# A windowed-attention block on one core: first layer norm read channels-first, and inverse softmax sums sent through device memory

**Trace summary.** One profiled execution on the slowest core, in us unless ns is written; L12 is line 12 of the kernel. 1 busy time (PEld: TensorE's weight loads), 2 busy tenths in 40 slices (PEclk: granted clock), 3 DMA queues, 4 the chain that ended last, 5 costly groups with the idle time before them and its releaser, 6 DMA issues.

```text
span 3995.2 us, 128731 instructions
## 1 busy us (share of the span) xinstructions
PE 3745.4 (94%) x45177; PEld 2455.0 (61%) x45177; DVE 2342.6 (59%) x7641; ACT 2432.2 (61%) x6842; POOL 1466.9 (37%) x4039
## 2 busy tenths in 40 slices
PE   8999999999999999999999999999999999999997
PEld 6666656666666666656656666666666666566664
DVE  4655655565565665656656555655656655565564
ACT  2666656666666666666666566665666666566564
POOL 3343433333333333333433333333333334334342
PEclk9999999999999999999999999999999999999998
DMA  4111111101111111101011111111111011111110
GB/s 148 44 33 34 44 40 34 45 34 34 51 34 34 38 34 45 37 31 44 34 40 44 34 34 50 34 34 45 33 40 44 31 37 34 43 41 34 34 44 22
DMA packets 103441, 162.03 MB, mean 41 GB/s; under 512 B 14081, under 2 KB 46849, under 8 KB 102738
## 3 DMA queue, kind: packets, MB, share of 16 engines
q1 hardware_dynamic: 102738, 153.05, 11.3%
HBM read 84.31 MB, written 34.64 MB: 30 GB/s over the span
## 4 chain that ended last, share of the span: by engine, by line
PE 80%; issue 9%; DVE 6%; ACT 4%; DVEq 0%; POOL 0%; ACTq 0%; DMA 0%; POOLq 0%; SPq 0%
PE d_bank L906 15%; PE d_bank L910 12%; PE pt_bank L990 11%; PE d_bank L914 11%; PE s_bank L938 9%; PE pv_bank L1019 8%; PE d_bank L917 3%; PE d_bank L924 3%; PE d_bank L899 3%; PE pv_bank L1022 2%; ACT probs L549 2%; DVE acc L789 2%; PE pt_bank L1000 1%; PE pt_bank L998 1%; ACT h2t L527 1%
## 5 line engine op out<-in xcount | busy, mean ns | idle before, releaser
L612 ACT ACTIVATE pts<-pt_bank 128x512 f32<-128x512 f32 (+1 forms) x1024 | 595.3, 581 | 1248.6 <-PE pt_bank L990 1226.3
L906 PE MATMUL d_bank<-ht,wqkv 128*128 128x256 f32 x4160 | 1047.6, 385 | 71.2 <-ACT qt L537 69.9
L549 ACT ACTIVATE probs<-probs,negm 128x272 f32<-128x272 f32 (+1 forms) x2050 | 1035.7, 507 | 38.7 <-DVE negm L756 37.0
L482 POOL TENSOR_SCALAR_AFFINE_SELECT pts<-pts 128x256 f32<-128x256 f32 x896 | 366.0, 408 | 1874.4 <-ACT pts L612 1874.4
L906 PEld LDWEIGHTS d_bank<-ht,wqkv 128*128 128x128 f32 x4160 | 741.8, 191 | 291.6 <-issue 122.4
L738 DVE COPY_PREDICATED s_bank<-beyond,s_bank 128x512 f32<-128x512 int8 x448 | 311.8, 696 | 954.5 <-PE s_bank L938 954.1
L756 DVE CUSTOM_DVE_ANT_0 probs<-s_bank,mask_none 128x272 f32<-128x272 f32 x1664 | 684.1, 434 | 78.7 <-issue 21.8
L990 PE MATMUL pt_bank<-ident,probs 128*128 128x128 f32 x3968 | 624.2, 279 | 75.7 <-ACT probs L549 42.3
L990 PEld LDWEIGHTS pt_bank<-ident,probs 128*128 128x128 f32 x3968 | 460.5, 141 | 359.1 <-issue 295.7
L484 POOL TENSOR_SCALAR_AFFINE_SELECT pts<-pts 128x256 f32<-128x256 f32 x1024 | 433.5, 423 | 282.0 <-ACT pts L612 282.0
L910 PE MATMUL d_bank<-wqkv,ht 128*128 128x512 f32 x1032 | 524.8, 611 | 0.8
(11 more groups left out here) (100 smaller groups left out, 3800.8 us busy)
## 6 DMA issues: line engine op xcount, KB each, us to landing
xin<-in_x SPq DMA_DIRECT2D x66, 512.0 KB, 4.4
x<-in_x SPq DMA_DIRECT2D x66, 512.0 KB, 3.6
out<-x SPq DMA_DIRECT2D x66, 512.0 KB, 2.8
kw<-kw SPq DMA_DIRECT2D x64, 512.0 KB, 3.5
gab<-scr_g SPq DMA_DIRECT2D x8, 512.0 KB, 4.9
wqkv<-in_w_qkv_t SPq DMA_DIRECT2D x1, 3072.0 KB, 19.5
wo<-in_wmod SPq DMA_DIRECT2D x1, 1024.0 KB, 5.7
x<-in_wmod SPq DMA_DIRECT2D x1, 1024.0 KB, 7.8
```

The costliest lines, as they stand in the source:

```text
L482: pool.affine_select(out=pair[:, :, FAR, :], in_=pair[:, :, DIAG, :], compare_op=ALU.is_ge, fill=0.0, base=-1, pattern=[[0, 2], [-1, P]], ...
L549: act.activation(probs[:, h, lo:KEPT], probs[:, h, lo:KEPT], ACT.Exp, scale=-1.0, bias=negm[:, tile, h:h + 1], accum_out=sums[:, tile, h:h ...
L612: act.activation(pts[:, h:h + 2, lo:3, :], pt_bank[:, :].rearrange("p (a b n) -> p a b n", a=2, b=2)[:, :, lo - 1:2, :], ACT.Copy).then_in ...
L906: return pe.matmul(bk[:, gi * CH:(gi + 1) * CH], wqkv[:, k, col:col + P], ht[:, par, k, :], start=k == 0, stop=k == KD - 1)
```

**Starting point.**

| | before |
|---|---|
| median time | 3996.33 us |
| profiled execution | 3997.03 us |
| its span | 3995.2 us |
| granted TensorE clock, mean | 0.991 |
| TensorE busy (weight loads apart) | 3745.4 us, 94% |
| VectorE busy | 2342.6 us, 59% |
| ScalarE busy | 2432.2 us, 61% |
| GpSimd busy | 1466.9 us, 37% |
| DMA queue of the transfers, share of 16 engines' span | 11.3% |
| a 512 KB load of xin, issue to landing, median | 4.4 us |
| chain that ended last, by engine | PE 80%, issue 9%, DVE 6%, ACT 4% |

**Task.**

```python
sa, ca, ga, sb, cb, gb = modulation(c, wmod)     # per batch, 512 values each
h = layernorm(x) * (1 + ca) + sa
x = x + ga * (windowed_attention(h @ w_qkv.T) @ w_out.T)
h = layernorm(x) * (1 + cb) + sb
s = h @ Win + bin_                               # 64 wide
g = einsum(relu(s[..., None] * W1 + b1), W2) + b2
x = x + gb * (g @ Wout + bout)
```

**Change tried.** The host also passes x channels-first (`x_t`, chunk x 128 channels x 4 x 256 rows). The mean and the inverse deviation of the rows still come from `xin`; GpSimd puts the deviation's inverse and its product with the mean into a 128x4 tile, VectorE turns that in 32x32 blocks, SyncE writes it to device memory and reads it back spread over all partitions, and VectorE multiplies and subtracts (`Z0` to `Z3`) on `xt`. ScalarE applies the per-channel scale and shift (`M0`, `M1`). T1a, T1b and X1 are gone. The inverse sums take the same way: VectorE turns 32x32 blocks, SyncE writes and reads them back spread over 32 partitions for each head. `rrep` and its transposes are gone. The table of slots is dealt out anew.

```diff
-         ("T1a", 1, 44), ("UP", 4, 43), ("T1b", 1, 44)]
+         ("UP", 4, 43)]
-    return {0: 44, 1: 103 + (33 if i % 8 == 1 else 195), 2: 44, 3: 0}[i % 4]
+    return {0: 44, 1: 103 + (11 if i % 8 == 1 else 195), 2: 44, 3: 0}[i % 4]
 ACT_SLOTS = ...
+                     *((27 + 2 * h, f"M{h}") for h in range(2)))
 DVE_SLOTS = ...
-                     (END["OP1"] + 5, "X2"), (END["OP1"] + 7, "LN1"), (END["T2b"] + 1, "X1"),
+                     (END["OP1"] + 5, "X2"), (7, "LN1"), (10, "Y"), *((20 + j, f"Z{j}") for j in range(4)),
 POOL_SLOTS = ...
-                      (END["OP1"] + 3, "LN2"), (END["OP1"] + 8, "LN1"))
+                      (END["OP1"] + 3, "LN2"), (8, "LN1"))
...
+            def spread_inverse(s, q):
+                turned, written = sp.to_reg(s.n(QUADS, q + 1 + CREDIT_RR)), sp.to_reg(s.n(64 * QUADS, 64 * q + 64))
+                sp.wait_ge(rr_ready, turned)
+                for b in range(4):
+                    sp.dma_start(scr_r[q % 2, :, b * DH:(b + 1) * DH], rinvt[b * DH:b * DH + 8, q % 2, :]).then_inc(rr_out, 16)
+                sp.wait_ge(rr_out, written)
+                for j in range(4):
+                    row = scr_r[q % 2, :, :].rearrange("(g j) t -> j g t", j=4)[j:j + 1, :, :]
+                    sp.dma_start(rts[j * DH:(j + 1) * DH, q % 2, :, :], row.to_broadcast([DH, 2, P])).then_inc(rts_in[q % 2], 16)
...
+                sp.wait_ge(ht_ready, staged)
+                sp.dma_start(xt[:, :, :], x_t[bass.ds(ahead2, 1), :, :, :].rearrange("c p k n -> p (c k) n")).then_inc(xt_loaded, 16)
...
+                spread_inverse(s, 0)
...
+                sp.wait_ge(scaled, turned)
+                for b in range(4):
+                    sp.dma_start(scr_s[:, b * DH:(b + 1) * DH], scale2t[b * DH:b * DH + 4, :]).then_inc(scale_out, 16)
+                sp.wait_ge(scale_out, chained)
+                row = scr_s.rearrange("v p -> (v p)").rearrange("(o n) -> o n", o=1)
+                sp.dma_start(spread[:, :, :].rearrange("p v n -> p (v n)"), row.to_broadcast([P, 2 * CH])).then_inc(spread_in, 16)
+                spread_inverse(s, 1)
                 sp.wait_ge(add_done, summed)
...
+                spread_inverse(s, 2)
+                spread_inverse(s, 3)
...
+            def deviations(s):
+                wait_apart(pool, (ln_pool, norm_val((s, 2), LN_POOL, LN_POOL)))
+                pool.tensor_copy(scale2[:, 0:2], rs[:, 6, :])
+                pool.tensor_tensor(scale2[:, 2:4], mv[:, :, 0], rs[:, 6, :], ALU.mult).then_inc(scaling, 1)
...
                 act.wait_ge(pt_ready, turn + 1)
-                act.wait_ge(o_ready, s.n(QUADS, m + CREDIT_O))
-                act.activation(tails[:, :], pt_bank[:, 0:3 * P], ACT.Copy).then_inc(pt_free, 1)
+                act.wait_ge(pv_ready, s.n(QUADS, m + CREDIT_PV))
+                act.activation(tails[:, :], pt_bank[:, 0:P], ACT.Copy).then_inc(pt_free, 1)
...
+                elif name[0] == "M":
+                    half, d_col = int(name[1]), act.snap(s.d_col())
+                    wait_apart(act, (z_done, s.n(4, 3 + half)))
+                    for kd in range(2 * half, 2 * half + 2):
+                        ins = act.activation(ht[:, s.k, kd, :], xt[:, kd, :], ACT.Identity,
+                                             bias=modt[:, SA, kd, bass.ds(d_col, 1)], scale=modt[:, CA, kd, bass.ds(d_col, 1)])
...
             def inverse(s, q):
                 dve.wait_ge(e_ready, s.n(SLOTS, 8 * q + 8))
-                dve.wait_ge(pt_ready, s.turn("P", q) + 1)
-                dve.reciprocal(rinv[:, :], sums[:, tile, h:h + 8]).then_inc(rr_ready, 1)
-                dve.wait_ge(rr_ready, s.n(2 * QUADS, 2 * q + 1 + CREDIT_RR))
-                dve.tensor_copy(rrep[:, :, :], rinv[:, :].unsqueeze(2).to_broadcast([P, 8, DH])).then_inc(rr_ready, 1)
+                dve.reciprocal(rinv[:, q % 2, 0:8], sums[:, tile, h:h + 8]).then_inc(inverted, 1)
+                wait_apart(dve, (inverted, s.n(QUADS, q + 1)))
+                dve.transpose(rinvt[:, q % 2, :], rinv[:, q % 2, :]).then_inc(rr_ready, 1)
 
             def normalize(s, m):
+                dve.wait_ge(rts_in[(m + 1) % 2], ...)
                 dve.wait_ge(pv_ready, s.n(QUADS, m + 1 + CREDIT_PV))
-                dve.tensor_tensor(ot[...], pv_bank[...], tails[:, P:3 * P], ALU.mult).then_inc(o_ready, 1)
+                dve.tensor_tensor(ot[...], pv_bank[...], rts[:, (m + 1) % 2, :, :], ALU.mult).then_inc(o_ready, 1)
...
+                elif name[0] == "Z":
+                    which, half = divmod(int(name[1]), 2)
+                    ...
+                    part = xt[:, 2 * half:2 * half + 2, :]
+                    dve.tensor_tensor(part, part, spread[:, which, :].unsqueeze(1).to_broadcast([P, 2, CH]),
+                                      (ALU.mult, ALU.subtract)[which]).then_inc(z_done, 1)
-                elif name == "X1":
-                    normalized((s, 3), xin[:, s.k, :, :], s.ready("T2b"))
+                elif name == "Y":
+                    wait_apart(dve, (scaling, s.n(1, 1)))
+                    dve.transpose(scale2t[:, :], scale2[:, :]).then_inc(scaled, 1)
...
             def tail(s, m):
-                pe.wait_ge(rr_ready, s.n(2 * QUADS, 2 * m + CREDIT_RR))
                 pe.wait_ge(pack_done, s.n(QUADS, m + CREDIT_PACK))
                 pe.wait_ge(pt_free, s.turn("P", m) + CREDIT_T)
-                pe.transpose(pt_bank[:, 0:P], ppack[:, :, :].rearrange("p h k -> p (h k)"), ident[:, :])
-                for g in range(2):
-                    ins = pe.transpose(pt_bank[:, (1 + g) * P:(2 + g) * P],
-                                       rrep[:, 4 * g:4 * g + 4, :].rearrange("p h d -> p (h d)"), ident[:, :])
+                ins = pe.transpose(pt_bank[:, 0:P], ppack[:, :, :].rearrange("p h k -> p (h k)"), ident[:, :])
                 ins.then_inc(pt_ready, 1)
...
                     if name == "QK0":
-                        pe.wait_ge(*s.taken("T1b", 1))
+                        pe.wait_ge(ht_ready, s.n(1, 0) + CREDIT_H)
```

More of the change, by code:

```diff
@@ L68 @@
 ACT_SLOTS = at_slots(*((END[x], x) for x in ORDER if x[0] in "TQV"),
-                     *((RELU_AT[j], f"U{j}") for j in range(8)))
+                     *((RELU_AT[j], f"U{j}") for j in range(8)), *((27 + 2 * h, f"M{h}") for h in range(2)))
 DVE_SLOTS = at_slots(*((8 * q + 6, f"I{q}") for q in range(QUADS)), *((8 * q + 6, f"N{q}") for q in range(QUADS)),
                      *((END[x], x) for x in ("OP0", "G", "DN0", "OP1", "DN1", "UP")), (END["OP1"] + 2, "LN2"),
-                     (END["OP1"] + 5, "X2"), (END["OP1"] + 7, "LN1"), (END["T2b"] + 1, "X1"),
+                     (END["OP1"] + 5, "X2"), (7, "LN1"), (10, "Y"), *((20 + j, f"Z{j}") for j in range(4)),
                      *((RELU_AT[j] + 1, f"A{j}") for j in range(8)))
 POOL_SLOTS = at_slots(*((8 * q + 6, f"K{q}") for q in range(QUADS)), *((END[x] + 1, x) for x in SUMS),
-                      (END["OP1"] + 3, "LN2"), (END["OP1"] + 8, "LN1"))
+                      (END["OP1"] + 3, "LN2"), (8, "LN1"))
 TURNS = []
@@ L85, with attention_block @@
 PER_TURN = len(TURNS)
-CREDIT_T, CREDIT_O, CREDIT_RR, CREDIT_PV, CREDIT_SEL, CREDIT_PACK, CREDIT_ADD, CREDIT_G = 1, 1, 1, 1, 1, 1, 2, 16
+CREDIT_T, CREDIT_O, CREDIT_RR, CREDIT_PV, CREDIT_SEL, CREDIT_PACK, CREDIT_ADD, CREDIT_G, CREDIT_H, CREDIT_IN = 1, 1, 1, 1, 1, 1, 2, 16, 1, 16
 LN_DVE, LN_POOL = 8, 12
-def attention_block(nc, x, w_qkv_t, w_out_t, win, bin_, w1, b1, w2, b2, wout, bout, c_t, wmod, out):
+def attention_block(nc, x, x_t, w_qkv_t, w_out_t, win, bin_, w1, b1, w2, b2, wout, bout, c_t, wmod, out):
     NB, S, D = x.shape
@@ L139, in attention_block @@
         tmp = sb("tmp", [P, 2, D])
+        xt = sb("xt", [P, KD, CH])
+        scale2 = sb("scale2", [P, DH])
+        scale2t = sb("scale2t", [P, DH])
+        spread = sb("spread", [P, 2, CH])
         xn = sb("xn", [P, 2, D])
@@ L158, in attention_block @@
         pts = sb("pts", [P, HEADS, 3, P])
-        tails = sb("tails", [P, 3 * P])
+        tails = sb("tails", [P, P])
         negm = sb("negm", [P, 2, HEADS])
         sums = sb("sums", [P, 2, HEADS])
-        rinv = sb("rinv", [P, 8])
-        rrep = sb("rrep", [P, 8, DH])
+        rinv = sb("rinv", [P, 2, DH])
+        rinvt = sb("rinvt", [P, 2, DH])
+        rts = sb("rts", [P, 2, 2, P])
         ot = sb("ot", [P, 2, G, P])
@@ L169, in attention_block @@
         cs = sb("cs", [P, 4, KD * NB])
+        scr_s = nc.dram_tensor("scr_s", (4, P), F32)
+        scr_r = nc.dram_tensor("scr_r", (2, 8, P), F32)
         scr_g = nc.dram_tensor("scr_g", (NB, 2, D), F32)
@@ L188, in attention_block @@
         keys_moved, prefix_moved = sem("keys_moved"), sem("prefix_moved")
+        xt_loaded, scale_out, spread_in = sem("xt_loaded"), sem("scale_out"), sem("spread_in")
+        scaling, scaled, z_done, ht_ready = sem("scaling"), sem("scaled"), sem("z_done"), sem("ht_ready")
         ln_dve, ln_pool, xn_ready = sem("ln_dve"), sem("ln_pool"), sem("xn_ready")
@@ L194, in attention_block @@
```

(77 more changed lines are left out.)

**Effect.** Slower: a run takes 3.3% more time than it did.

The changed kernel takes 4130.91 us (median of 4 runs, 4127.59 to 4137.52) where the kernel before took 3998.35 us in the runs beside it: a ratio of 1.0331, 95% interval 1.031 to 1.0351. It is slower by 133 us; 3892 us had been forecast. In the runs further down, one execution of 17409 us, of the kernel with only its middle slots put back, stands far from that kernel's other three (4077 to 4080 us) and is left out of its ratio.

What follows compares the result with a forecast made beforehand. The prediction took TensorE to bound the kernel: 3996 us less 113 for transposes plus 10 for waits for maxima gave 3893, stated as 3892 us, with 8 chances in 10 for 3855 to 3950 us.

Steps and rivals of the forecast that it cites:

- no new wait opens: Condition on the claim that fewer TensorE instructions shorten the kernel; only 10 us was added, for waits for VectorE's maxima.
- TensorE bounds the kernel: Where the change acts, TensorE is busy 94% of the span and holds 80% of the chain of waits.
- 16 transposes a step at 0.11 us give 113 us: On TensorE, eight first-norm and eight inverse-sum transposes go per chunk: 1.76 us for each of 64 chunks.
- VectorE gains some 80 us of work, off the path: VectorE loses about 150 us and gains some 230 us, an estimate, standing near 61%, off the path on average.
- waits for its maxima grow by 10 us: TensorE already waits 51 us for VectorE's negated maxima; 10 us was added for more of that.
- Two dependent transfers fit into eight slots: Inverse sums and scales pass through device memory in under 9 us a pair, hidden within eight slots, about 15 us.
- The strongest way to a slower kernel: SyncE's single queue delivers inverse sums late, delaying maxima: 1 us in each of 256 quads, 4140 us; slower overall: 0.08.

**Why the prediction was wrong.**

The main cause of the result is the new placement of TensorE's untouched jobs. The table of slots is computed from the weights of the jobs; when two jobs and part of a third went, the rule moved the others by up to three slots, and with them the jobs of other engines that hang on their ends. With the changed kernel's work all in place and only the old table restored it took 3928 us instead of 4131: the table costs 203 us. The old kernel with the new table and none of the new work took 4161 us instead of 3997, 164 us more. The forecast had no term for this, which is the step that failed: it took for granted that no new wait opens, priced only what was removed and added, and put the new order of everything else at nothing, though the diff says that the table is dealt out anew. With the old table the changed kernel is 36 us above the 3892 us forecast.

How the table costs time was shown for two parts of it. A projection of keys (QK2) now ends in the slot in which the next job for the same bank (QK3) begins, with a single short transpose job between. ScalarE empties the bank only after the copy and the exponentials of that slot. In one step TensorE waits 1.30 us for it, and 0.80 us at the next such place (between QK3 and V2): 88.5 and 52.0 us in all, waits that the kernel before does not have. With nearly all of the late slots put back and nothing else, these waits vanish, but TensorE's wait for exponentials grows from 66.4 to 131.9 us, so that 86 us come back and not 140. The output projection ends one slot later, which carries VectorE's statistics of the second norm from before a batch of fresh scores to behind its first maximum; TensorE's wait for exponentials is 66.4 us in the changed kernel, and 11.2 us with the middle slots alone put back, which gives 52 us. That the statistics cause it is read from the traces, as that run also moved the first projection of values.

The remaining 65 us (203 less 86 and 52) are not tied to one cause. Both of those runs left three jobs where the new table has them. One of these, the third part of the second projection of values (V22), stands one slot later and behind a set of transposes; there TensorE waits 0.48 us for an exponential, and the stretch takes 5.71 us instead of the 5.01 us of the whole old table, some 45 us over 64 steps (an estimate from these two). No run moved it alone.

The trace agrees here with the Trainium skill, "Perfetto Trace Analysis", section "Matmuls": independent matmul groups should rotate through the PSUM banks so that the emptying of one overlaps the matmuls of the next. The jobs did rotate, through two banks. But the job between, of four transposes, streams for only 0.44 us, while ScalarE's copy began 1.1 us after the last record of QK2 and took 0.58 us.

Point by point:

- TensorE bounds the kernel, so fewer of its instructions shorten it. Right in direction. With the old table the exchange of work gains 69 us.
- 16 transposes a step at 0.11 us give 113 us. The term was too large. The 0.11 us is their spacing in the stream, and that much comes off only where the stretch does not end in a wait for another engine. Leaving 14 of them out of the old kernel, with nothing added, gave 65 us, 0.073 us each, so that 16 are worth some 75 us (an estimate from that rate).
- VectorE gains some 80 us of work, off the path, and waits for its maxima grow by 10 us. With the old table VectorE's busy time is 94 us higher (2436 against 2343 us). TensorE's waits for maxima grew by 21 us, from 59.8 to 80.4, twice the 10 us. In the time little of this is left: 75 less the 69 us gained makes about 6 us for all new work together, less than the runs' intervals can tell, and the granted clock was 0.987 against 0.991, whose part in it was not measured. Cutting the four new passes to 8 columns changed the time by 3 us, which is inside the intervals.
- Two dependent transfers fit into eight slots. Right: the read back of the inverse sums lands 1.9 us after its issue, and the multiplication by them waited for it once in 257 times, for 4.1 us.
- The strongest way to a slower kernel is that the inverse sums come late. This was the wrong rival. The kernel became slower by another way, the waits of the new table, which the forecast did not have.

**What to carry to other kernels.**

When a kernel's order comes from a rule over weights, a change that removes work is two changes, and the order of the jobs that were not touched can cost more than the removed ones bring. Compare the two tables before the sum, look for jobs that share a bank with only a short one between, and hold the old order fixed as a control. Price a removed instruction by its spacing in the stream only where the stretch behind it ends in no wait for another engine; two thirds of it came off here. When one of several waits in a row is removed, read what the next one grew to before calling the difference its price. When a table is put back in parts, check that the parts make up the whole before calling what is left over an interaction.

**What the runs showed of the hardware.**

VectorE's turn of a 128x32 tile in 32x32 blocks took 212 ns, hardly more than the reciprocal of 8 columns (197 ns). TensorE's 128x128 float32 transposes have records of 275 ns and follow one another every 0.11 us, and pauses of 0.1 to 0.2 us behind one of them show as no idle time: with a job cut from four transposes to one, the next matmuls started 0.09 us later than that spacing would give, and the ones behind them 0.62 us after these instead of 0.43. The mean granted clock did not follow how busy TensorE was: 0.986 in the changed kernel (busy 89% of the span) and 0.987 with the old table (93%), 0.991 in the kernel before (94%) and 0.994 in that kernel with the new table (90%).
